# Three passes for every pair's keys and values, ten u turned by DMA, and new orders for five engines

### What is the reference?

```
fused = einsum("btkc,ock->bto", x.reshape(B, 125, 2, 256), conv_w) + conv_b
h = layernorm(gelu(layernorm(fused, ln1_g, ln1_b) + mean of the two rows), ln2_g, ln2_b)
n = layernorm(h)                                  # name "a" in the kernel
scores = n @ qk @ n.T / 16, causal;  h = h + softmax(scores) @ (n @ ov)
n = layernorm(h)                                  # name "3" in the kernel
q = round(n * 127 / max|n|) * max|n| / 127        # per token
gate, up = silu(q @ ternary(w_gate).T), q @ ternary(w_up).T        # 1024 columns
u = gate * up, rounded to 8 bits per token in the same way
h = h + u_rounded @ ternary(w_down).T
```

### What does the change do?

Pairs 3, 4 and 5 get `hT_hi` and `hT_lo` steps, so that all eight pairs take three passes. The turns of u for sequences 1, 3, 4 and 6 go from TensorE's list to SyncE's (DMA turns 0 to 9 after). `att_scale` is gone for sequences 2, 3 and 12 to 15, `ffn_scale` for 5, 6, 8 and 12; their additions are VectorE's. VectorE also takes normalizations `norm_3` 5, 6, 7, 9 and 10 (8 goes to ScalarE) and `norm_a` 3, 10 and 15, `q_int` 3 and 4, `u_int` 0, `attn_hi` 0, `copy_hT` 4 and `hT_lo` 0; it gives up `copy_v` 3 and 5, `copy_pT` 6, `copy_uT` 14, `hT_hi` 6 and `u_round` 14. Some small steps change sides too. The activations of pairs 5 and 6 are loaded ahead of the feed-forward weights. The two repetitions in `bias_rest` become one instruction each. The orders are made anew with VectorE and GpSimd taken as excluding each other.

TensorE's, ScalarE's and SyncE's lists stand here in full, VectorE's and GpSimd's up to where pair 0 is through its first normalization; the functions are the same but for `bias_rest`.

```diff
 TENSOR_ORDER = """
-    conv:0/0 turn_x:0/1 conv:1/2 turn_x:1/3 conv:2/0 conv:3/1 turn_x:2/2 turn_x:3/3 conv:4/0 weight_total:0/2
-    conv:5/1 turn_h:1/2 conv:6/3 turn_h:0/2 make_aT:1/0 turn_x:5/1 make_v:1/2 turn_x:4/0 make_aT:0/1 make_v:0/2
-    make_scores:1/1 make_scores:0/3 turn_h:2/2 conv:7/0 turn_p:0/2 turn_p:1/3 turn_x:6/1 make_pv:0/2 make_aT:2/3
-    make_pv:1/1 make_scores:2/3 turn_h:3/2 make_v:2/0 turn_x:7/1 turn_p:2/2 make_v:3/3 make_aT:3/0 make_pv:2/2
-    turn_h:5/3 make_scores:3/0 make_aT:5/1 make_v:5/3 turn_p:3/2 turn_q:0/0 make_scores:5/1 make_up:0 turn_h:4/3
-    make_gate:0 make_pv:3/0 make_aT:4/2 turn_p:5/1 turn_q:1/3 make_gate:1 make_pv:5/0 make_up:1 make_gate:2
-    turn_h:6/1 make_scores:4/3 make_up:2 make_v:4/2 make_gate:3 turn_p:4/0 make_aT:6/1 make_up:3 make_pv:4/3
-    make_v:6/2 turn_h:7/0 make_gate:4 make_scores:6/1 make_up:4 make_gate:5 make_aT:7/2 make_gate:6
-    make_scores:7/3 make_up:5 make_v:7/0 turn_p:6/2 turn_u:1/1 turn_p:7/3 make_up:6 make_pv:6/2 make_gate:7
-    make_pv:7/0 make_up:7 down:0/3 make_gate:8 turn_u:3/2 make_up:8 turn_u:4/1 make_gate:9 down:1/0 make_up:9
-    make_gate:10 turn_u:6/3 down:3/2 make_up:10 make_gate:11 down:2/0 down:4/1 turn_q:6/3 make_up:11 make_gate:12
-    down:6/3 make_up:12 down:5/0 make_gate:13 turn_q:7/2 make_up:13 down:7/3 make_gate:14 make_up:14 down:8/0
-    make_gate:15 turn_u:10/2 make_up:15 turn_u:11/1 down:9/0 turn_u:12/3 down:10/2 turn_u:13/1 down:11/3 down:12/2
-    turn_u:15/1 turn_u:14/3 down:13/0 down:15/2 down:14/1
+    conv:0/1 turn_x:0/0 conv:1/3 conv:2/0 turn_x:1/1 turn_x:2/3 conv:3/2 conv:5/0 turn_x:3/3 conv:4/1 turn_h:1/0
+    weight_total:0/2 conv:6/3 turn_h:0/2 turn_x:5/0 turn_x:4/1 make_aT:1/2 make_v:1/0 make_aT:0/1
+    make_scores:1/2 turn_h:2/3 make_scores:0/1 conv:7/0 turn_p:1/2 make_v:0/1 turn_p:0/3 turn_x:6/2 make_aT:2/1
+    make_pv:0/3 turn_h:3/0 make_scores:2/2 turn_x:7/0 make_pv:1/3 make_v:2/1 make_aT:3/2 turn_h:5/0 turn_p:2/3
+    make_v:3/1 make_scores:3/2 make_pv:2/0 make_aT:5/1 make_v:5/3 turn_p:3/2 make_scores:5/0 turn_q:0/3
+    make_pv:3/1 turn_h:4/2 make_gate:0 turn_p:5/0 make_up:0 turn_q:1/1 make_gate:1 make_up:1 make_aT:4/2
+    make_gate:2 turn_h:6/0 make_up:2 make_scores:4/2 make_gate:3 make_pv:5/1 make_up:3 make_v:4/3 turn_p:4/0
+    make_aT:6/1 make_gate:4 make_pv:4/0 make_scores:6/1 turn_h:7/2 make_up:4 make_v:6/3 make_gate:5 turn_p:6/0
+    make_up:5 make_aT:7/1 make_gate:6 make_pv:6/2 make_scores:7/3 make_up:6 make_gate:7 make_v:7/1 turn_p:7/2
+    make_up:7 down:0/0 make_pv:7/1 make_gate:8 make_up:8 down:1/2 make_gate:9 down:3/3 make_up:9 make_gate:10
+    down:2/0 turn_q:6/2 make_up:10 make_gate:11 down:4/1 make_up:11 down:5/3 make_gate:12 make_up:12 down:6/3
+    make_gate:13 down:7/0 turn_q:7/1 make_up:13 turn_u:10/3 make_gate:14 turn_u:11/0 down:8/1 make_up:14
+    make_gate:15 down:10/1 make_up:15 down:11/0 turn_u:13/3 turn_u:12/1 down:9/2 down:13/3 turn_u:14/0 down:12/2
+    turn_u:15/1 down:14/0 down:15/3
 """
 VECTOR_ORDER = """
-    bias_parts:0 bias_left:0 bias_middle:0 bias_rest:0
-    double_ln1:0 sum_x:0 stats_1:0 stats_1:1 moments_1:0 scale_1:1 scale_1:0 add_skip:0
-    add_skip:1 stats_1:3 stats_1:2 stats_2:0 moments_1:1 stats_2:1 moments_2:0 scale_1:2 scale_2:1 scale_2:0
...
+    bias_parts:0 bias_left:0 bias_middle:0 bias_rest:0 double_ln1:0 sum_x:0 stats_1:0 stats_1:1 moments_1:0
+    scale_1:0 scale_1:1 add_skip:1 add_skip:0 stats_2:1 sum_x:2 stats_2:0 stats_1:3 attn_hi:0 stats_1:2
+    moments_2:0 moments_1:1 scale_1:2 scale_1:3 scale_2:1 stats_1:5 add_skip:3 add_skip:2 stats_1:4 scale_2:0
...
 SCALAR_ORDER = """
-    attn_hi:0 gelu:0 attn_hi:1 gelu:1 weight_abs:0 weight_abs:1 gelu_sum:4 gelu_sum:5 weight_abs:2 square_2:4
-    square_2:5 norm_a:3 gelu_sum:7 norm_2:5 norm_a:2 norm_2:4 gelu_sum:6 square_2:7 square_2:6 copy_hT:1 hT_hi:1
-    norm_a:1 norm_a:0 copy_hT:0 hT_hi:0 copy_aT:1 norm_2:6 norm_2:7 gelu:5 copy_v:1 copy_aT:0 norm_a:5 copy_v:0
-    norm_a:4 gelu:4 exp:2 copy_hT:2 exp:1 exp:0 exp:3 hT_hi:2 copy_pT:0 norm_2:10 copy_pT:1 norm_2:11 copy_aT:2
-    norm_a:6 norm_a:7 att_scale:2 att_scale:3 copy_hT:3 exp:5 exp:4 copy_v:2 gelu:6 copy_pT:2 norm_3:0 norm_a:10
-    norm_a:11 norm_2:9 norm_2:8 copy_aT:3 copy_hT:5 gelu:7 norm_3:2 norm_3:3 exp:7 exp:6 copy_aT:5 norm_a:9
-    norm_a:8 norm_3:4 copy_pT:3 norm_3:5 exp:10 exp:11 copy_hT:4 silu:0 norm_2:15 norm_2:14 copy_pT:5 copy_qT:1
-    silu:1 norm_a:12 norm_a:13 copy_aT:4 silu:2 copy_hT:6 norm_3:6 norm_3:7 exp:9 exp:8 copy_v:4 q_int:2 copy_pT:4
-    silu:3 norm_a:15 norm_a:14 q_int:3 copy_aT:6 copy_v:6 copy_hT:7 norm_3:10 silu:4 norm_3:11 u_int:0 silu:5
-    norm_3:9 copy_aT:7 exp:13 exp:12 exp:14 exp:15 silu:6 copy_v:7 q_int:4 copy_pT:7 att_scale:12 att_scale:13
-    silu:7 att_scale:15 u_int:2 copy_uT:1 silu:8 att_scale:14 ffn_scale:0 copy_uT:3 silu:9 norm_3:13 ffn_scale:1
-    norm_3:12 copy_uT:4 silu:10 u_int:5 copy_uT:6 silu:11 norm_3:15 norm_3:14 ffn_scale:2 u_int:7 ffn_scale:3
-    silu:12 u_int:8 ffn_scale:6 ffn_scale:5 silu:13 copy_qT:7 u_int:9 ffn_scale:4 silu:14 ffn_scale:8 ffn_scale:7
-    silu:15 copy_uT:10 copy_uT:11 copy_uT:12 ffn_scale:10 copy_uT:13 ffn_scale:11 ffn_scale:12
+    gelu:0 gelu:1 weight_abs:0 gelu_sum:5 gelu_sum:4 square_2:5 square_2:4 weight_abs:1 norm_a:2 norm_2:5
+    norm_2:4 weight_abs:2 attn_hi:1 gelu_sum:6 norm_a:1 copy_hT:1 gelu_sum:7 hT_hi:1 norm_a:0 copy_hT:0
+    square_2:6 hT_hi:0 square_2:7 gelu:5 gelu:4 copy_aT:1 norm_a:4 norm_a:5 norm_2:6 copy_v:1 copy_aT:0 norm_2:7
+    copy_hT:2 hT_hi:2 exp:1 exp:3 exp:2 exp:0 copy_pT:1 norm_2:10 copy_v:0 norm_a:7 norm_2:11 copy_pT:0 norm_a:6
+    norm_2:9 copy_aT:2 norm_2:8 copy_hT:3 hT_hi:3 exp:4 exp:5 gelu:6 norm_a:11 copy_v:2 gelu:7 copy_hT:5
+    copy_aT:3 hT_hi:5 copy_pT:2 norm_3:0 copy_v:3 exp:7 norm_3:2 exp:6 copy_aT:5 norm_3:3 norm_a:8 copy_v:5
+    copy_pT:3 norm_a:9 exp:11 exp:10 silu:0 hT_hi:4 norm_2:14 norm_2:15 silu:1 norm_3:4 norm_a:12 norm_a:13
+    copy_pT:5 copy_aT:4 silu:2 copy_hT:6 hT_hi:6 exp:8 exp:9 q_int:2 silu:3 copy_pT:4 copy_v:4 norm_a:14
+    copy_aT:6 silu:4 exp:13 copy_hT:7 exp:12 u_int:1 silu:5 copy_v:6 copy_pT:6 norm_3:11 norm_3:8 copy_aT:7
+    silu:6 exp:14 exp:15 silu:7 copy_v:7 copy_pT:7 u_int:3 u_int:2 norm_3:13 norm_3:12 silu:8 u_int:4 silu:9
+    ffn_scale:0 u_int:5 ffn_scale:1 silu:10 copy_qT:6 u_int:6 ffn_scale:3 silu:11 u_int:7 norm_3:15 norm_3:14
+    ffn_scale:2 silu:12 ffn_scale:4 u_int:8 silu:13 copy_qT:7 ffn_scale:7 copy_uT:10 silu:14 u_int:9 copy_uT:11
+    silu:15 ffn_scale:10 ffn_scale:11 copy_uT:13 copy_uT:12 copy_uT:14
 """
 GPSIMD_ORDER = """
-    sum_x:1 rstd_1:0 sum_x:2 attn_lo:0 rstd_1:1 rstd_2:0 sum_x:3     rstd_1:2 attn_lo:1 rstd_2:1 center_2:2 rstd_a:0 rstd_1:3     rstd_a:1 var_eps_2:2 rstd_2:2 shift_2:2 h_scale:2 var_eps_2:3 hT_lo:1 rstd_2:3 rstd_1:5 shift_2:3
-    hT_lo:0 rstd_1:4 rstd_a:2 h_scale:3 h_shift:3 rstd_2:5 rstd_1:6 shift_2:5 hT_lo:2     rstd_a:3 h_scale:5 h_shift:5 add_att:3 rstd_2:4 add_att:2 rstd_3:0     rstd_a:5 rstd_3:1 rstd_1:7 h_scale:4 h_shift:4 q_round:0 q_round:1     rstd_a:4 rstd_2:6 rstd_3:2 shift_3:2 rstd_2:7 q_scale:1 q_round:2 shift_2:7 q_round:3     rstd_a:6 h_scale:7 q_steps:1 q_scale:2 h_shift:7 rstd_3:3 shift_3:3 q_round:5 hT_lo:6 q_steps:2
...
+    sum_x:1 rstd_1:0 rstd_1:1 attn_lo:0 rstd_2:0 rstd_1:2 rstd_2:1 sum_x:3 var_eps_2:2 rstd_a:1 rstd_2:2
+    rstd_1:3 rstd_a:0 shift_a:0 h_scale:2 rstd_1:5 h_shift:2 rstd_1:4 hT_lo:1 attn_lo:1 rstd_a:2 var_eps_2:3
...
 SYNC_ORDER = """
-    turn_q:2 turn_q:3 turn_u:0 turn_q:4 turn_q:5 turn_u:2 turn_u:5 turn_u:7 turn_u:8 turn_u:9 store:1 store:2
-    store:0 store:3 store:4 store:5 store:6 store:8 store:7
+    turn_q:2 turn_u:0 turn_q:3 turn_q:4 turn_u:1 turn_u:3 turn_u:2 turn_q:5 turn_u:4 turn_u:5 turn_u:6 turn_u:7
+    turn_u:8 store:0 turn_u:9 store:3 store:2 store:4 store:1 store:5 store:6 store:7 store:8
 """
 LOADS = ("conv_w0", "first_xT0", "conv_w1", "bias", "first_xT1", "b1", "ln1", "xT1", "xT2", "ln2", "qk", "ov",
-         "xT3", "xT4", "w_raw0", "w_raw1", "w_raw2", "xT5", "xT6", "xT7")
+         "xT3", "xT4", "xT5", "xT6", "w_raw0", "xT7", "w_raw1", "w_raw2")
...
                 dve.wait_ge(*done("bias_middle", 0))
                 middle = slice(BIAS_COPIES, 2 * BIAS_COPIES)
                 low = slice(2 * BIAS_COPIES, 3 * BIAS_COPIES)
-                for n in range(PAIR):
-                    dve.tensor_copy(bias_rows[middle, n, :], bias_mid[middle, :])
-                    last = dve.tensor_tensor(bias_rows[low, n, :], bias_left[low, :], bias_mid[low, :], ALU.subtract)
-                last.then_inc(signal("bias_rest", 0), 1)
+
+                def both_of(part, lanes):
+                    return part[lanes, :].rearrange("p (n c) -> p n c", n=1).broadcast_to([BIAS_COPIES, PAIR, C])
+
+                dve.tensor_copy(bias_rows[middle, :, :], both_of(bias_mid, middle))
+                dve.tensor_tensor(bias_rows[low, :, :], both_of(bias_left, low), both_of(bias_mid, low),
```

(53 more changed lines are left out.)

### What does the profiler show before the change?

How to read it: one execution, slowest core, us unless ns; L and a number is a source line. 1 busy time by engine, 2 the same in 40 slices (tenths; PEclk the granted TensorE clock), 3 DMA queues, 4 the chain that set the end, 5 groups by cost and what they waited for, 6 DMA issues and landing times.

```text
span 144.3 us, 2981 instructions; the slowest of 8 cores (142.8 to 144.3 us)
## 1 busy us (share of the span) xinstructions
PE 134.9 (93%) x862; PEld 113.2 (78%) x862; DVE 129.5 (90%) x342; ACT 107.5 (75%) x197; POOL 104.1 (72%) x180
## 2 busy tenths in 40 slices
PE   7989996499999999998999999999999999999990
PEld 7858885388889988887878687877967788778990
DVE  5194699999999999999999999999999999999971
ACT  3000816686867695799989999999899999998910
POOL 7009999273699919784847869768899996999350
PEclk9999999789999999999999999999999999999997
DMA  4999999950000000000000000113014007568245
GB/s 109 255 303 272 316 338 313 334 201 0 0 2 5 2 2 0 0 0 0 5 0 0 2 5 9 27 39 73 5 36 92 17 2 77 96 88 245 76 126 163
DMA packets 12761, 13.11 MB, mean 91 GB/s; under 512 B 9221, under 2 KB 9951, under 8 KB 12362
## 3 DMA queue, kind: packets, MB, share of 16 engines
q1 hardware_dynamic: 12694, 12.90, 33.0%
q10 hardware_dynamic: 52, 0.03, 0.1%
HBM read 8.78 MB, written 2.05 MB: 75 GB/s over the span
## 4 chain that ended last, share of the span: by engine, by line
PE 50%; DVE 19%; POOL 10%; issue 7%; ACT 5%; DMA 5%; SPq 2%; DVEq 0%; POOLq 0%; ACTq 0%
PE up_ps L1297 10%; PE gate_ps L1297 10%; PE ring L1318 10%; DMA xT<-in_x_turned 5%; PE ring L1196 4%; PE ring L1164 3%; PE ring L1268 3%; PE ring L1288 3%; POOL rstd L481 3%; POOL zx L454 3%; DVE w_int L811 2%; DVE stats L844 2%; PE ring L1250 2%; POOL hT_lo L515 2%; DVE rows L900 2%
## 5 line engine op out<-in xcount | busy, mean ns | idle before, releaser
L1164 PE MATMUL ring<-conv_sb,xT 128*125 128x256 f32 x128 | 30.8, 394 | 0.6 <-DMA xT<-in_x_turned 0.6
L1164 PEld LDWEIGHTS ring<-conv_sb,xT 128*125 128x125 f32 x128 | 25.0, 197 | 5.2 <-DMA xT<-in_x_turned 1.3
L1066 DVE SCALAR_TENSOR_TENSOR u<-up_ps,step_up,u 125x1024 f32<-125x1024 f32 x16 | 20.3, 1271 | 0.6 <-ACT u L717 0.4
L1072 DVE TENSOR_REDUCE u_max<-u 125x1 f32<-125x1024 f32 x16 | 19.2, 1208 | 0.0
L481 POOL TENSOR_TENSOR rstd<-mv,neg_half 125x2 f32<-125x2 f32 x22 | 16.9, 773 | 2.9 <-DVE mv L851 2.8
L717 ACT ACTIVATE u<-gate_ps,step_gate 125x1024 f32<-125x1024 f32 x16 | 18.1, 1129 | 0.5 <-PE gate_ps L1297 0.3
L1297 PE MATMUL up_ps<-w_tern,qT 128*125 128x512 bf16 x64 | 16.5, 380 | 0.3 <-DVE qT L1052 0.3
L1297 PE MATMUL gate_ps<-w_tern,qT 128*125 128x512 bf16 x64 | 16.5, 380 | 0.0
L1318 PE MATMUL ring<-w_tern,uT 128*125 128x256 bf16 x128 | 16.0, 273 | 0.0
L558 POOL TENSOR_SCALAR u<-u,u_scale 125x1024 f32<-125x1024 f32 x14 | 15.7, 1122 | 0.1
L1318 PEld LDWEIGHTS ring<-w_tern,uT 128*125 128x125 bf16 x128 | 14.2, 137 | 1.1
(11 more groups left out here) (148 smaller groups left out, 373.4 us busy)
## 6 DMA issues: line engine op xcount, KB each, us to landing
xT<-in_x_turned SPq DMA_DIRECT2D x7, 500.0 KB, 11.1
...
```

The source lines that it names most:

```text
L1066: dve.scalar_tensor_tensor(out=u[0:T, i % U_BUFS, :], in0=up_ps[0:T, :], scalar=step_up[0:T, i:i + 1], in1=u[0:T, i % U_BUFS, :], op0=ALU. ...
L1072: dve.tensor_reduce(u_max[0:T, i:i + 1], u[0:T, i % U_BUFS, :], AX_X, ALU.max, apply_absolute_value=True).then_inc(signal("u_max", i), 1)
L1164: last = pe.matmul(dst, xT[:, PAIR * p + n, j, :], conv_sb[:, j, :], start=(p == 0 and n == 0 and j == 0), stop=(p > 0 and n == PAIR - 1 a ...
```

### What were the times without the change?

| | before |
|---|---|
| time, median of 3 runs | 146.85 us (146.0 to 147.04) |
| time of the profiled execution | 146.19 us |
| its span, slowest core | 144.3 us (cores 142.8 to 144.3) |
| TensorE matmul busy | 134.9 us (93%) |
| VectorE busy | 129.5 us (90%), 342 instructions |
| ScalarE busy | 107.5 us (75%), 197 instructions |
| GpSimd busy | 104.1 us (72%), 180 instructions |
| chain that ended last | PE 50%, DVE 19%, POOL 10%, issue 7%, ACT 5%, DMA 5% |

### What happened to the run time?

The kernel now needs 2.3% more time.

The kernel after took 150.37 us in the median of four executions, beside 146.94 us (146.0 to 147.21) of the kernel before on the same chip. The ratio is 1.0226 [1.0165, 1.0288]: the change made the kernel slower by 2.3%, 3.4 us. The profiled execution took 149.46 us.

A forecast was written before the change was run, and what follows sets the result against it. Two engines were taken as the bound: VectorE setting the pace up to 74 us, TensorE the end. 146.85 - 2.3 (TensorE) + 0.5 (VectorE's leftover) - 0.2 (bias steps, loads) = 144.8 us, range 141.2 to 149.5 us.

The forecast's parts named there:

- Up to 74 us VectorE sets the pace, and the 1.2 us that TensorE loses there count as nothing: Up to 74 us: VectorE, 9.66 to 9.97 us busy of 10, leads; two pairs' 1.2 us less TensorE work counts nothing.
- TensorE loses 2.3 us behind 74 us, and that comes off the time: Behind 74 us: pair 4 in three passes gives 0.58 us, four turns of u 1.76 us; -2.3 us.
- VectorE gains 8 us as its rows last, but instructions that wait for GpSimd will shorten: VectorE, 98% busy: net about +8 us at old lengths; shorter instructions could pay for most of the extra ones.
- The seven net normalizations: VectorE's added normalizations, seven net at 790 ns each: up to 5.5 us more work.
- GpSimd is relieved of ten additions: GpSimd loses six attention and four output additions, so VectorE's instructions that seem to wait for it could shorten; no separate size.
- +0.5 us for what is left over: VectorE's added work not paid for by shorter instructions: +0.5 us on the kernel's time.
- -0.2 us for fewer bias steps and earlier loads: Whole kernel: fewer bias steps and the earlier loads together take off 0.2 us.
- The strongest way to the other side: VectorE the only bound, 150 us: VectorE's instructions keep their lengths, about half its 8 us shows: 150 us; slower by over 1% was given 0.21.

### Why was the prediction wrong?

The kernel was forecast at 144.8 us (141.2 to 149.5 us), faster, and took 150.4 us, slower by 3.4 us or 2.3%.

The main cause: TensorE was given 3.5 us less to do and stands still 6.5 us more (15.4 instead of 8.9 us, the time between its steps beyond their undisturbed lengths). The new orders of the five engines' lists feed it later than the old ones. More than half of the new waits arise ahead of 76 us: at the turn of q of pair 0 TensorE was already 3.5 us late (75.78 and 72.30 us, 1.0 us of it because the scores of pair 5 now stand ahead), and at its last product 3.4 us (143.72 and 140.30 us). The new waits have three parts.

- **1.4 us at the end, shown.** The turn of u 9 goes by DMA, as it did before, but the new lists scale and round u 9 behind u 10 and u 11: its turn is issued 3.7 us ahead of the moment at which TensorE is free for the product, where before it was issued 4.6 us ahead of its product, and TensorE waits 1.3 us (medians). With that one turn put back on TensorE the kernel took 149.0 us beside 150.1 us, and the stretch from the last product of up to the last of down fell from 8.58 to 7.22 us. With VectorE's ten new additions cut to 8 columns, which lets u 9 be scaled 0.75 us earlier, the same 1.36 us fell away.
- **1.6 us between 76 and 135 us, where VectorE is full, not isolated.** From the end of its first product with the up part to the end of its last, VectorE was busy 52.36 of 53.41 us before and 55.24 of 55.54 us after. The new waits stand ahead of products of gate and up, and none ahead of the products of the four u whose turns the change gave to the DMA. That VectorE's load is what makes them is hardly borne out: with 2.5 us less of additions these waits fell by 0.3 us, and the last product of up came forward by 0.47 us.
- **3.4 us between 41 and 76 us, placed but not explained.** A kernel that has the new first half and the old second half has this loss, one with the old first half doesn't, so it lies in the new first half; it isn't the loads, since TensorE is at the same place at 40.5 us. The trace shows GpSimd held up by VectorE's weight steps there, by 7.4 us in 30 to 80 us, before 3.3 us, and the chain of waits runs through GpSimd from 45 to 62 us. But moving the largest block of GpSimd to VectorE (149.8 and 150.6 us), reordering four steps (150.1 us) and giving the weight steps another form (which held GpSimd up just as much) won nothing. All of them left GpSimd's steps lying over weight steps of VectorE. That GpSimd's being held up is the cause is argued, not shown.

The prediction step by step:

- *Up to 74 us VectorE sets the pace, and the 1.2 us that TensorE loses there count as nothing.* This step failed, and it is the one that the measured time hangs on most: the sum had no term for what the new orders do to that stretch. TensorE's waits up to the turn of q of pair 0 grew from 7.0 to 10.4 us against 1.2 us of work less. VectorE, which was to set the pace, was no longer full there: from 60 to 70 us it was busy 8.81 us of 10 where it had 9.66 us before.
- *TensorE loses 2.3 us behind 74 us, and that comes off the time.* This step failed too. The sizes were right (1.43 us for keys in three passes, 0.44 us for a turn of u), the reading wasn't: that the chain of waits runs through TensorE without a gap says that it had its operands in time, not that they would be there any earlier. In the kernel after, 3.0 us of new waits (1.6 and 1.4 us) took the place of that work. Nor does a turn that leaves TensorE come free: the four turns of u given to the DMA in the old lists, and nothing else, took away 1.76 us of TensorE's work and made the kernel 3.8 us longer (151.1 beside 147.3 us, a single execution). The new lists did not pay this price, as those four products come late enough in them.
- *VectorE gains 8 us as its rows last, but instructions that wait for GpSimd will shorten.* The direction was right: VectorE's busy time rose by 1.2 us in all. The price was misread. The 790 ns of a plain normalization were the mean of one of 372 ns and one of 1209 ns that waited for a rounding of GpSimd; the six of this form in the kernel after took 398 ns in the mean. The seven net normalizations that were put at up to 5.5 us are 2.8 us at that length.
- *GpSimd is relieved of ten additions.* Its busy time did not fall, it rose from 104.1 to 106.6 us: it got the low parts of three more pairs and the sum of x 6, and was held up more.
- *+0.5 us for what is left over.* This is the term that was mis-sized. The busy time of an engine was taken for the measure of what the new lists cost; the cost was in waits, 6.5 us of them.
- *-0.2 us for fewer bias steps and earlier loads.* Nothing came of it at 40.5 us (40.54 and 40.51 us).
- *The strongest way to the other side: VectorE the only bound, 150 us.* The time came near it, by luck for the most part, as the mechanism was another: VectorE is the full engine from 79 to 135 us, but that stretch holds 1.6 us of the new waits, and 4.8 us lie ahead of it and behind it.
